# DeepFM on one core: all sixteen blocks computed singly, relus on VectorE, three gathers by single rows

**Profiler page.** How to read it: one execution, slowest core, us unless ns; L and a number is a source line. 1 busy time by engine, 2 the same in 40 slices (tenths; PEclk the granted TensorE clock), 3 DMA queues, 4 the chain that set the end, 5 groups by cost and what they waited for, 6 DMA issues and landing times.

```text
span 141.7 us, 5559 instructions
## 1 busy us (share of the span) xinstructions
PE 108.3 (76%) x2260; PEld 100.2 (71%) x2260; DVE 37.8 (27%) x192; ACT 26.4 (19%) x114; POOL 96.9 (68%) x106
## 2 busy tenths in 40 slices
PE   0003796384399999982879998999999889998982
PEld 0003786284399998981879988989898787877871
DVE  0551000000041400000054203353426243625331
ACT  0000400000009132000044332131323131312221
POOL 0577777777777777787777777777787777777300
PEclk9999999969959999999699999999999999999999
DMA  3999993222111101111101111111111111121100
GB/s 75 281 353 395 360 347 52 17 12 14 15 19 14 18 13 19 15 15 15 14 12 19 17 15 19 17 20 19 19 19 19 17 16 19 19 24 14 14 5 0
DMA packets 7209, 8.45 MB, mean 60 GB/s; under 512 B 3024, under 2 KB 5297, under 8 KB 7183
## 3 DMA queue, kind: packets, MB, share of 16 engines
q10 hardware_dynamic: 2921, 6.23, 13.1%
q0 software_dynamic: 3264, 1.73, 10.8%
q1 hardware_dynamic: 998, 0.14, 1.3%
HBM read 8.09 MB, written 0.00 MB: 57 GB/s over the span
## 4 chain that ended last, share of the span: by engine, by line
POOL 66%; issue 22%; DMA 5%; PE 3%; DVE 1%; POOLq 1%; ACT 1%; DVEq 0%
POOL quad_rows L244 61%; POOL pair_rows L244 5%; DMA quad_rows<-table,row_id 3%; DMA slot<-slots 2%; PE ps L524 1%; POOLq L76 1%; PE ps L510 1%; PE ps L536 0%; DVE h_t L400 0%; DVE h_t L411 0%; ACT r L644 0%; ACT r L636 0%; ACT probs L649 0%; PE ps_row L558 0%; DVE r L416 0%
## 5 line engine op out<-in xcount | busy, mean ns | idle before, releaser
L244 POOL DMA_INDIRECT quad_rows<-table,row_id x94 | 89.0, 947 | 28.7 <-issue 28.7
L424 PE MATMUL ps<-x_t,w_sb 128*128 128x128 f32 (+1 forms) x224 | 37.2, 338 | 26.5 <-DVE x_t L295 13.5
L424 PEld LDWEIGHTS ps<-x_t,w_sb 128*128 128x128 f32 (+1 forms) x224 | 34.9, 247 | 28.6 <-issue 23.4
L510 PE MATMUL ps<-w_sb,x_t 128*32 128x128 f32 (+1 forms) x896 | 30.1, 274 | 1.8 <-DVE x_t L358 1.8
L510 PEld LDWEIGHTS ps<-w_sb,x_t 128*32 128x32 f32 (+1 forms) x896 | 23.8, 110 | 3.5 <-DVE x_t L358 3.1
L424 PE MATMUL ps<-h,w_sb 128*128 128x128 f32 x160 | 18.5, 275 | 0.0
L424 PEld LDWEIGHTS ps<-h,w_sb 128*128 128x128 f32 x160 | 18.2, 192 | 0.0
L524 PE MATMUL ps<-w_sb,h_t 128*32 128x128 f32 x512 | 15.6, 274 | 2.5 <-DVE h_t L400 2.5
L524 PEld LDWEIGHTS ps<-w_sb,h_t 128*32 128x32 f32 x512 | 13.5, 110 | 4.7 <-DVE h_t L400 4.7
L295 DVE STREAM_TRANSPOSE x_t<-quad_rows 128x128 f32<-128x128 f32 x12 | 3.7, 312 | 48.7 <-DMA quad_rows<-table,row_id 48.6
L244 POOL DMA_INDIRECT pair_rows<-table,row_id x8 | 7.7, 964 | 6.7 <-DVE row_id L283 4.5
(11 more groups left out here) (71 smaller groups left out, 67.9 us busy)
## 6 DMA issues: line engine op xcount, KB each, us to landing
w_sb<-w ACTq DMA_DIRECT2D x7, 512.0 KB, 9.1
quad_rows<-table SPq DMA_DIRECT2D x224, 0.1 KB
w_sb<-w ACTq DMA_DIRECT2D x2, 1024.0 KB, 13.0
quad_rows<-table,row_id POOLq DMA_INDIRECT x94, 2.8
quad_rows<-table ACTq DMA_DIRECT2D x32, 0.1 KB
w_sb<-w ACTq DMA_DIRECT2D x1, 312.0 KB
pair_rows<-table,row_id POOLq DMA_INDIRECT x8, 3.7
slot<-slots SPq DMA_DIRECT2D x1, 78.0 KB, 4.3
```

The lines of the kernel that those rows point to most:

```text
L244: pool.indirect_dma_start(out=dst, out_offset=None, in_=table, in_offset=bass.IndirectOffsetOnAxis(ap=row_id[:, at:at + 1], axis=0),).then ...
L424: return nc.tensor.matmul(ps_, w[0:rhs.shape[0], k, m * P:m * P + P], rhs, start=start, stop=stop, skip_group_check=True)
L510: mm = nc.tensor.matmul(in_quarter(tail_l0[half], j), x_t[0:rows_, k, tail_cols[n]], quarter(w0_sb[0:rows_, k, :], j)[:, some], start=(i = ...
```

**Timings so far.**

- time, median of 3 (range): 143.81 us (143.04 to 144.7)
- profiled execution: its time, its span: 143.55 us, 141.7 us
- busy: PE, DVE, ACT, POOL: 108.3, 37.8, 26.4, 96.9 us
- chain that ended last: POOL, issue, DMA, PE: 66%, 22%, 5%, 3%
- gathers on POOL: 94 of quads, 8 of pairs
- DMA rate, first six fortieths of the span / rest: up to 395 / under 55 GB/s

**Task.**

```python
emb = emb_tables[f_idx, x_sparse]            # 512 x 26 rows of 32 floats
lin = lin_tables[f_idx, x_sparse]            # 512 x 26
s = emb.sum(axis=1)
fm_logit = 0.5 * ((s * s).sum(axis=-1) - (emb * emb).sum(axis=(1, 2)))
h = concat([emb.reshape(512, 26 * 32), x_dense], axis=1)     # 512 x 845
h = relu(h @ W0 + b0)                        # 1024 wide
h = relu(h @ W1 + b1)                        # 512 wide
h = relu(h @ W2 + b2)                        # 256 wide
dnn_logit = (h @ Wout + bout)[:, 0]
return sigmoid(lin.sum(axis=1) + fm_logit + dnn_logit)       # 512, float32
```

**Patch.** All 16 blocks are computed singly; the code for groups is gone. VectorE does the relus of layers 0 and 1 ahead of its transposes. Quad 4 of blocks 7, 11 and 15 is fetched by single rows (384 rows, 48 batches of eight): SyncE takes batches 0 to 15 and 28 to 47, ScalarE 16 and 17 among its weight loads and one in each of blocks 0 to 9. Semaphores of the gathers are reused every four blocks. ScalarE's first transfer waits for the first slots. In the diff the loops over n are, in this order, those of VectorE, TensorE (its body only) and ScalarE, where the squares come ahead of the fetch and the square of the sum and the sigmoid behind it.

```diff
-GROUPS = [range(0, 4), range(4, 8)]
-TAILS = range(8, 16)
-BY_ROW = ((0, 14), (0, 15))
-ACT_ROWS = 32
-LOADED = 16
+BLOCKS = 16
+RING = 4
+BY_ROW = ((4, 7), (4, 11), (4, 15))
+LOADED = 8
+BATCHES = len(BY_ROW) * P // LOADED
+ACT_WEIGHTS = range(16, 18)
+ACT_SINGLE = [range(18 + n, 19 + n) for n in range(10)]
+SP_BATCHES = (range(0, 16), range(28, 48))
+def gather_order():
+    order = [(TAIL_SLICE, 0)]
+    for b in range(BLOCKS):
+        if b % 2 == 1 and b != BLOCKS - 1:
+            order.append((TAIL_SLICE, b // 2 + 1))
+        order += [(q, b) for q in range(QUADS) if (q, b) not in BY_ROW]
+    return order
...
-    FIRST = pair_column(1, GROUPS[1][0] // 2)
+    FIRST = 2 * QUADS + 2
...
-        def fetch_rows(queue, engine, singles):
+        def fetch_rows(queue, engine, batches):
             queue.wait_ge(first_bytes_ready, 1)
-            for first in range(singles[0], singles[-1] + 1, LOADED):
+            for batch in batches:
                 _, at = nc.values_load_multi_w_load_instructions(
-                    first_byte[0:1, first:first + LOADED], engines=[engine], min_val=0,
-                    max_val=(rows - 1) * ROW_BYTES,
+                    first_byte[batch:batch + 1, :], engines=[engine], min_val=0, max_val=(rows - 1) * ROW_BYTES,
...
+            pool.wait_ge(ids_ready, 1)
+            for at, (k, b) in enumerate(gather_order()):
+                if at == FIRST:
+                    pool.wait_ge(ids_ready, 2)
+                if k == TAIL_SLICE:
+                    gather(pair_gathered[b], pair_rows[:, b, :], at)
+                else:
+                    if k == 0 and b >= RING:
+                        pool.wait_ge(x_ready[b - RING], SLICES)
+                    gather(gathered[b % RING][k], quad_rows[:, k, b, :], at)
...
+            for n in range(BLOCKS):
+                more = n + 1 < BLOCKS
+                for part_ in range(2):
+                    dve.wait_ge(l0_done, 2 * n + part_ + 1)
+                    nc.vector.tensor_scalar(r1[:, n, part_ * P:(part_ + 1) * P], l0_out[n % 2][part_], 0.0, None,
+                                            ALU.max).then_inc(r1_ready, 1)
+                    dve.wait_ge(r1_ready, 2 * n + part_ + 1)
+                    nc.vector.transpose(h1_t[:, n, part_ * M1 // 2:(part_ + 1) * M1 // 2, :],
...
+                if more:
+                    if n % 2 == 0 and n + 2 < BLOCKS:
+                        turn_pair(n + 2)
+                    turn_quads(n + 1, [0])
+                sum_block(n)
...
+                dve.wait_ge(l1_done, n + 1)
+                nc.vector.tensor_scalar(r2[:, n, :], l1_out, 0.0, None, ALU.max).then_inc(r2_ready, 1)
...
+                l1_bias(n)
+                if more:
+                    l0_slices(n + 1, [0])
+                l1_all(n)
+                if more:
+                    l0_slices(n + 1, [1, 2])
+                sum_features(n)
+                l2_all(n)
...
+            act.wait_ge(slot_loaded[0], 16)
             act.dma_start(x_t[PAIR:TAIL, TAIL_SLICE, :], dense_t).then_inc(dense_loaded, 16)
...
+            fetch_rows(act, mybir.EngineType.Activation, ACT_WEIGHTS)
             w1_rows = w1.rearrange("(m p) n -> p m n", p=P)
...
+            for n in range(BLOCKS):
+                act.wait_ge(x_ready[n], SLICES)
...
+                if n < len(ACT_SINGLE):
+                    fetch_rows(act, mybir.EngineType.Activation, ACT_SINGLE[n])
+                act.wait_ge(zeroed, 1)
+                act.wait_ge(s_done, n + 1)
...
```

More of the change, by code:

```diff
@@ L19, with deepfm @@
 ORDER = [TAIL_SLICE] + list(range(QUADS))
-GROUPS = [range(0, 4), range(4, 8)]
-TAILS = range(8, 16)
+BLOCKS = 16
+RING = 4
 QUARTERS = P // BLOCK
-BY_ROW = ((0, 14), (0, 15))
-ACT_ROWS = 32
-LOADED = 16
[L28 to L50, removed]
+BY_ROW = ((4, 7), (4, 11), (4, 15))
[11 more added lines that the diff above has]
+    return order
+def deepfm(nc, table, slots, single_slots, w0, w1, w2, dense_t, columns, bias, out_weights, out):
     rows, ROW = table.shape
@@ L60, in deepfm @@
     VOCAB = rows // FEATURES
-    BLOCKS = BATCH // BLOCK
     PAIRS = BLOCKS // 2
     GATHERS = slots.shape[2]
-    SINGLES = single_slots.shape[2]
     ROW_BYTES = 4 * ROW
-    FIRST = pair_column(1, GROUPS[1][0] // 2)
+    FIRST = 2 * QUADS + 2
     M1, M2, M3 = H1 // P, H2 // P, H3 // P
[L68 to L73, removed]
+    assert BATCH == BLOCKS * BLOCK and D == BLOCK and QUADS * P + TAIL == IN and H3 == 2 * P
+    BOUT, SEL = 0, 1
     COLUMNS = columns.shape[1]
@@ L144, in deepfm @@
         warm_set = sem("warm_set")
-        weight_set = sem("weight_set")
         id_step = sem("id_step")
         ids_ready = sem("ids_ready")
-        gathered = [[sem(f"gathered{g}_{k}") for k in range(SLICES)] for g in range(len(GROUPS))]
-        x_ready = sem("x_ready")
+        stored = sem("stored")
+        weight_set = sem("weight_set")
+        zeroed = sem("zeroed")
+        one_set = sem("one_set")
+        bias_loaded = sem("bias_loaded")
+        out_weight_loaded = sem("out_weight_loaded")
+        pair_gathered = [sem(f"pair_gathered{n}") for n in range(BLOCKS // 2)]
+        gathered = [[sem(f"gathered{b}_{q}") for q in range(QUADS)] for b in range(RING)]
+        x_ready = [sem(f"x_ready{b}") for b in range(BLOCKS)]
         l0_done = sem("l0_done")
-        h1_ready = sem("h1_ready")
+        r1_ready = sem("r1_ready")
+        h1_t_ready = sem("h1_t_ready")
         l1_done = sem("l1_done")
-        h2_ready = sem("h2_ready")
+        r2_ready = sem("r2_ready")
+        h2_t_ready = sem("h2_t_ready")
         l2_done = sem("l2_done")
-        h3_ready = sem("h3_ready")
+        dnn_ready = sem("dnn_ready")
+        emb_step = sem("emb_step")
+        emb_ready = sem("emb_ready")
         squares_ready = sem("squares_ready")
-        emb_step = sem("emb_step")
-        emb_sum_ready = sem("emb_sum_ready")
         lin_ready = sem("lin_ready")
+        pair_part_ready = sem("pair_part_ready")
         part_ready = sem("part_ready")
-        pair_part_ready = sem("pair_part_ready")
         part_full = sem("part_full")
-        wide_ready = sem("wide_ready")
         s_done = sem("s_done")
@@ L167, in deepfm @@
         probs_ready = sem("probs_ready")
[L168 to L205, removed]
+        l0_out = [[ps1[:, 2 * n + half, 0, 0:P] for half in range(2)] for n in range(2)]
+        l1_out = ps2[:, 0, 0, 0:H2 // QUARTERS]
+        l2_out = ps2[:, 1, 0, 0:H3 // QUARTERS]
+        s_out = ps3[0:BLOCK, 0, 0:D]
+        row_out = ps_row[0:1, 0:BLOCK]
+        cols = [slice(b * BLOCK, (b + 1) * BLOCK) for b in range(BLOCKS)]
@@ L217, in fetch_rows @@
                     skip_runtime_bounds_check_because="VectorE has clamped these rows into the table")
-                for single, byte in enumerate(at, first):
+                for single, byte in enumerate(at, batch * LOADED):
                     unit, p = divmod(single, P)
@@ L226, in _ @@
         def _(sp):
-            for n, some in enumerate((slice(0, FIRST), slice(FIRST, GATHERS))):
-                sp.dma_start(slot[:, :, some], slots[:, :, some]).then_inc(slot_loaded[n], 16)
+            sp.dma_start(slot[:, :, 0:FIRST], slots[:, :, 0:FIRST]).then_inc(slot_loaded[0], 16)
             sp.dma_start(single_slot[:], single_slots).then_inc(single_slot_loaded, 16)
-            fetch_rows(sp, mybir.EngineType.SP, range(ACT_ROWS, SINGLES))
+            sp.dma_start(slot[:, :, FIRST:GATHERS], slots[:, :, FIRST:GATHERS]).then_inc(slot_loaded[1], 16)
+            for batches in SP_BATCHES:
+                fetch_rows(sp, mybir.EngineType.SP, batches)
             whole = out.rearrange("(a b) -> a b", a=1)
-            last = TAILS[-1] * BLOCK
-            sp.wait_ge(probs_ready, len(GROUPS))
-            sp.wait_ge(tail_probs, len(TAILS) - 1)
+            last = (BLOCKS - 1) * BLOCK
+            sp.wait_ge(probs_ready, BLOCKS - 1)
             sp.dma_start(whole[:, 0:last], probs[:, 0:last]).then_inc(stored, 16)
-            sp.wait_ge(tail_probs, len(TAILS))
+            sp.wait_ge(probs_ready, BLOCKS)
             sp.dma_start(whole[:, last:], probs[:, last:]).then_inc(stored, 16)
@@ L283, in row_ids @@
                 nc.vector.tensor_tensor(row_id[:, some], wrapped[:, some], row0, ALU.max).then_inc(ids_ready, 1)
[L285 to L290, removed]
-                    nc.vector.transpose(both[:, :, 0, :], pair_rows[0:PAIR, pairs, 0:D])
-                    nc.vector.transpose(both[:, :, 1, :], pair_rows[PAIR:P, pairs, 0:D]).then_inc(x_ready, 1)
-                else:
-                    dve.wait_ge(gathered[g][k], len(blocks) * 16)
-                    nc.vector.transpose(x_t[:, k, cols(g)].rearrange("p (n b) -> p n b", b=BLOCK),
-                                        quad_rows[:, k, blocks[0]:blocks[-1] + 1, 0:D]).then_inc(x_ready, 1)
@@ L329, in _ @@
             row_ids(0, slice(0, FIRST))
-            row_ids(1, slice(FIRST, GATHERS))
             raw, row0, byte0 = (single_slot[:, n, :] for n in range(3))
```

(196 more changed lines are left out.)

222 lines of the change are left out of this document (45 added, 177 removed).

**Predicted.** The prediction took GpSimd's queue of gathers to bound the kernel in every stage. One gather fewer, less behind the last gather and an earlier start, 1.24 + 0.4 + 0.5 = 2.1 us off 143.8, gave 141.8 us, range 140.3 to 145.5.

**Effect.** Change in run time: -1.3%.

The changed kernel takes 141.82 us (141.29 to 142.14, 6 runs) against 143.67 us before on the same chip: ratio 0.9869, interval 0.9832 to 0.9906, so 1.85 us less. The profiled execution took 141.93 us, with a span of 140.0 us (141.7 before).

The account below looks back on a forecast made before the run.

Parts of the forecast that it names:

- the earlier start: At the start, first ids wait until 3.99 for their slots; weights now queue behind a smaller transfer, taken as 0.5 us.
- the saving behind the last gather: At the end, only one slice of layer 0 (0.65 us) stays behind the last gather, about 0.4 us saved.
- GpSimd's queue of gathers: In every stage the path to the end is this queue: 0.94 us per gather after 0.30 us of issue.
- one gather fewer: In GpSimd's queue, dropping one more gather makes the last one begin 1.24 us sooner than 131.57.
- TensorE's backlog from the late weights: At the start, a wait for weights of perhaps 6 us is made good within five blocks, at 6.65 us a block.
- The rival, SyncE too late with its rows: SyncE issues 288 rows, not 224; with a fixed gap, batches end at 142, giving 153 us; chance about one in four.
- The relus on VectorE: The relus go from ScalarE to VectorE, which has room for them, being 27% busy.

**Why the time came out near the forecast, and which steps missed.**

The forecast was 141.8 us; 141.82 us was measured, a gain of 1.85 us. The direction and the main cause were forecast rightly. That the sum fits so well is in part luck: of its three terms the earlier start was 0.65 us too small and the saving behind the last gather 1.17 us too large, which cancel in part, and the terms as written come to 141.7 us, 0.1 us below the figure forecast.

- **The cause.** GpSimd's queue of gathers sets the end, before and after. Its last gather starts at 129.07 us instead of 131.57 us, 2.50 us sooner: 1.25 us for one gather fewer, 1.15 us because the first gather starts at 3.83 us instead of 4.98 us, and 0.1 us besides. Of the 2.50 us, 0.77 us are given back behind the last gather. Both parts were priced by themselves. With the missing gather put back into the changed kernel (and fewer single rows to fetch) the time rose by 1.3 us. With only the wait that lets the slots travel ahead of the weights added to the old kernel, its last gather started 1.12 us sooner and the time fell by 0.76 us. In the trace a gather of a quad keeps GpSimd busy 0.94 to 0.95 us, and the 101 gathers follow one another 1.25 us apart. The Trainium skill, "DMA: Bandwidth & Descriptors", section "SWDGE vs HWDGE vs iDMA", says that transfers issued from GpSimd have their descriptors computed there in software; the trace agrees in so far as GpSimd is busy that long with each gather.
- **One gather fewer, forecast at 1.24 us: right**, by the pitch in the trace (1.25 us) and by the 1.3 us that the gather put back cost.
- **The earlier start, forecast at 0.5 us: too small.** It was 1.15 us. The slots were ready for VectorE at 2.88 us instead of 3.99 us. Two causes overlap: the wait alone brought the old kernel's first gather to 4.00 us, the smaller piece of slots (14 columns for 26) without the wait brought the new one's to 4.18 us, both together to 3.83 us.
- **Only one slice of layer 0 left behind the last gather, forecast to save 0.4 us: wrong.** Three slices stay behind it, and the stretch from the last gather's start to the last layer 1 grew from 4.47 to 5.24 us. VectorE turns quads 3, 4 and 5 of block 15 only behind its last product for block 14, which ended at 131.51 us, and quad 3 then waited for its gather until 131.81 us. Fetching quad 4 by single rows could not shorten that: with those rows left out altogether, three quads were still turned together and the time did not change. How much of the 0.77 us is the spread of landing times is open: quad 3 landed 4.0 us after its gather began, the longest of the late gathers that the trace times (2.5 to 4.0 us), and in the execution profiled without those single rows the stretch was 4.71 us.
- **TensorE's backlog from the late weights, forecast as 6 us made good in five blocks: mis-sized.** The second half of layer 1's weights let block 0 go on only at 28.36 us, and VectorE's first wait for rows after block 0 is in block 14, at 125.25 us. From the first relu of block 1 (35.59 us) to that of block 10 (98.88 us) a block took 7.03 us, not 6.65; 0.25 us of that are pauses of TensorE for which the profile shows no releaser. The chain of waits therefore names TensorE with 75% in this execution, although VectorE still waited 0.30 us for the last rows. That this is a near tie and not a new bound is shown by the gather put back (1.3 us longer) and by three gathers and the last single rows left out (2.7 us shorter), with TensorE's work unchanged. Where those pauses were short, TensorE caught up and the chain named GpSimd again: with the last single rows left out the pauses came to 0.4 us, TensorE waited for rows from 101.4 us on (block 11), and GpSimd had 64% of the chain. Even there the backlog lasted ten blocks, not five.
- **The rival, SyncE too late with its rows, did not come about, by little and partly by luck.** The forecast took a start at 7 us, a gap of 1.0 us between batches of eight, 3.4 us for a batch and an end at 129 us. The gap was 0.91 us, but a batch took 3.48 us (125.21 us for 36); the rows came in time because the first went at 5.05 us, and the last was out at 130.26 us. In the changed kernel without the wait for the slots the first row went at 6.97 us, close to the start assumed: there the last was out at 132.05 us, VectorE waited 0.86 us for single rows and the kernel took about 0.75 us more. SyncE's loads of addresses into registers, which the trace lists as TENSOR_LOAD, took 0.80 us for eight addresses and 1.23 us for sixteen (medians): half as many registers saved a good third of a load, about 0.05 us for each register. The Trainium skill, "DMA: Bandwidth & Descriptors", section "Latency and other measured facts", gives a floor of about 600 ns for a `tensor_load`; the trace agrees, as both lie above it.
- **The relus on VectorE** were forecast to cost nothing. From the last layer 1 to the end of the span it is 5.66 us before and 5.69 after, which agrees for that stretch; neither this move nor computing the first eight blocks singly was tried by itself.

**What to carry to other kernels.**

Where one queue issues the same costly operation from start to end, count its operations and find its first start: here a gather of 1.25 us was worth 1.3 us, and an end of the queue 1.12 us sooner was worth 0.76 us. Before moving work off that queue, work out when the queue that takes it over is done; here its last row was out only 1.2 us after the last gather had begun, and 1.9 us of delay made it the bound. A chain that names another engine after a change is not yet a new bound: it is one execution's chain. Put one operation back and see.

**What was not expected of the hardware.**

- A backlog taken away can bring waits, and with them a lower clock. With the weights ahead of the rows TensorE had no backlog and waited 1.51 us for rows of block 14, in a stretch in which it was busy 2.39 of 3.90 us; the granted clock in the next 3.1 us was 0.59 and layer 1 took 3.17 us instead of 1.93. In the profiled execution with one gather put back it waited 1.14 us, the clock was then 0.52 and the same layer took 3.52 us. With the last single rows left out a wait of 1.29 us had no such consequence (1.93 us), so the wait alone does not tell.
- TensorE pauses for which the profile shows no releaser: nine in the changed kernel between 54 and 132 us, of 0.15 to 0.50 us each, 3.0 us together; two, 0.5 us together, in the same program without the wait for the slots; two, 0.4 us together, with the last single rows left out; none in the kernel before. Some come at the same place of the program: the one at 54.09 us, two matmuls before the end of a slice of block 4, is there in four of the six traces of the changed kernel and its variants (0.28 to 0.56 us). Their cause was not looked into.
